# State-space stream: B rows through one PSUM bank and a product in two halves, with four decay halves in place of three

## The chip, the cores and the metric

One core of one Trainium2 chip runs the whole kernel. The metric is the device time of one execution in microseconds, as a median of several runs.

## The reference, cut to what matters

The program is a chain of eight blocks (attention, experts, a local transformer) over a residual stream of 2 batches x 1024 tokens x 128 features, with a layer norm around each. The change touches the seventh alone, a bidirectional Mamba block. For each direction it computes:

```
xp = silu(causal_dw_conv(x @ W_in[:, :Di] + b, conv_w, conv_b));  z = (x @ W_in + b)[..., Di:]
dt, Bm, Cm = split(xp @ W_xproj)                  # R, N and N columns; Di = 256, N = 16
delta = softplus(dt @ W_dt + b_dt);  A = -exp(A_log)
dA = exp(delta[..., None] * A)
dBx = delta[..., None] * Bm[:, :, None, :] * xp[..., None]
h = dAt * h + dBxt;   y_t = einsum('bdn,bn->bd', h, ct)     # over the 1024 tokens in order
out = x + ((y + xp * Dp) * silu(z)) @ W_out + b_out
```

The two directions are then mixed by a sigmoid gate.

## The kernel before, in words

`mamba_stream` (L2571) works through J = 4 sequences (2 directions x 2 batches), numbered j = 0 to 3. Each has K = 32 rounds, k = 0 to 31: 2 chunks of 128 channels x 16 states n. Round g = 32 j + k handles one state of one chunk over all 1024 tokens, channels on partitions, tokens along the free dimension, in two halves of 512. Each round is made by four engines:

- TensorE, `spread(g)` (L2751): two bf16 matmuls with a selecting matrix copy row n of B onto all 128 partitions, into the two PSUM banks `bspread` (L2759). It waits until the product of the round before has read them (`in_done`).
- VectorE, `enter(g)` (L3066): one product of 1024 elements, B times delta times x, into one of six `state` buffers (L3073).
- ScalarE, `fade(g, half)` (L2919): the decay exp(delta A) of a half into one of three PSUM banks `decay` (L2926). It waits until the scan that used the bank three halves before is done.
- VectorE, `scan(g, half)` (L3076): the recurrence h = decay x h + state over 512 tokens, in place (L3082).
- GpSimd: the product of the state with row n of C (L3044). The SP queue loads that row onto all partitions from DRAM, three buffers (L2656).
- TensorE, `accumulate(g - 5)` (L2763): adds the result over the 16 states with two fp32 matmuls by the identity into the PSUM banks `yacc` (L2768). When k modulo 16 is 3 it does this for two rounds at once, and when it is 4 for none.

The order on each engine is written out by hand. VectorE: scan half 0 of g, product of g + 1, scan half 1 of g. TensorE: `spread`, `accumulate`, then the round's front work. Front work is the preparation of the next sequence and the end of the one before, dealt out over the rounds, at most two 128x512 fp32 matmuls in one (`turn`, `conv`, `project`, `gate_in`, `bc_rows`, `lag`, L2790 to L2834). All of it goes through one PSUM bank, `front`, which `claim` lets TensorE write when ScalarE has kept the unit before. ScalarE, in round k: `fade(g, 0)`, the keep of this round's front unit (none, one or two activations that read the bank), `fade(g, 1)`, and in some rounds a step on kept data. These are silu (L2863, L2877) after rounds 8, 11, 17 and 28 (10 and 28 in the last sequence), and the two activations of softplus (L2902, L2904) after rounds 24 and 30, and after round 2 of sequence 0. Front units with a keep stand in rounds 0, 1, 4, 5, 6, 7, 8, 11, 14, 17, 18, 20, 21, 23, 24, 26, 27 and 28. Two activations of keep stand in 18, 20, 21, 23, 24 and 26.

At the end of each 16 rounds VectorE runs `close` (L3086): two steps that add the skip path to `yacc`, and two products with the gate (L3091, L3097). It stands after scan half 1 of rounds 18 and 2, which makes it the work between rounds 19 and 20, and 3 and 4, in the terms of the product that precedes it.

PSUM has eight banks: three of decay, two of B, two of y, one of front.

Of the kernel before, what the change touches and what calls it, by code (L numbers as in the profile page):

```python
# [18 lines left out]
ALU = mybir.AluOpType  # L19
# [8 lines left out]
BANK = 512  # L28
# [2337 lines left out]
DI, NS, RANK, TAPS = 256, 16, 64, 4  # L2366
# [204 lines left out]
def mamba_stream(nc, m, s, w, U, negA, Wconv, Wd, corr, outT, crows):  # L2571
# [3 lines left out]


    K, J = NCH * NS, 2 * BATCH
    STATES, ROWS, DECAYS, LAG, AHEAD = 6, 3, 3, 5, 12
    PAD = TAPS - 1
    spare = (s + 1) % 2 * WPART[0] + WIDTHS[s + 1]  # L2580
    assert spare + (NCH + 3) * SEQ <= WCOLS
# [2 lines left out]
    at = s % 2 * WPART[0] + sum(n for _, _, n in PACKS[s][:-2])  # L2584
    assert [name for name, _, _ in PACKS[s][-2:]] == ["WinT", "WxT"]
    rows = m.weights[:, at:at + SEQ]
    with Phase(nc, "stream") as ph:
# [8 lines left out]
        crow_more = m.XN[:].rearrange("p (a t) n -> p a (t n)", a=2)  # L2596
        back = U[:, 0:TPB, :]
        decay = ph.ps("decay", DECAYS)
        bspread = ph.ps("bspread", 2)
        yacc = ph.ps("yacc", 2)  # L2600
        front = ph.ps("front", 1)
        (pad_clear, pick_done, select_done, front_done, front_kept, conv_ready, gate_ready, rest_done, mid_done,
# [10 lines left out]
        def part(half):  # L2613
            return slice(half * BANK, (half + 1) * BANK)
# [17 lines left out]
        def bank(n):  # L2632
            if n > AHEAD:
                return front[:, 0, :]
            return (front[:, 0, :], yacc[:, 0, :], yacc[:, 1, :], bspread[:, 0, :], bspread[:, 1, :], decay[:, 0, :],
                    decay[:, 1, :], decay[:, 2, :])[(n - 1) % 8]

        def delta_of(j, ch):
            return delta[:, (NCH * j + ch) % 3, :]
# [22 lines left out]
        def _(pe):  # L2662
# [85 lines left out]
                                            start=True, stop=True)  # L2748
                return last

            def spread(g):  # L2751
                if g == 0:
                    pe.wait_ge(front_kept, AHEAD)
                    pe.wait_ge(select_done, 1)
                if g % K == 0:
                    pe.wait_ge(lo_done, g // K + 1)
                pe.wait_ge(in_done, g)
                for half in range(2):
                    last = nc.tensor.matmul(bspread[:, half, :], select[:, g % NS, :], BC3[:, g // K % 2, part(half)],  # L2759
                                            start=True, stop=True)  # L2760
                last.then_inc(b_done, 1)

            def accumulate(g):  # L2763
                pe.wait_ge(hc_done, g + 1)
                if g % NS == 0:
                    pe.wait_ge(skipped, 2 * (g // NS))
                for half in range(2):
                    last = nc.tensor.matmul(yacc[:, half, :], m.ident[:], state[:, g % STATES, part(half)],  # L2768
                                            start=(g % NS == 0), stop=(g % NS == NS - 1))
                last.then_inc(y_used, 1)  # L2770
# [10 lines left out]
                    lag(0, ch, half, range(NCH))  # L2781
            for g in range(J * K):
                j, k, n = g // K, g % K, g // K + 1
                spread(g)
                if k % NS == 3 and g >= K // 2:
                    accumulate(g - LAG)
                    accumulate(g - LAG + 1)
                elif k % NS != 4 and g >= LAG:
                    accumulate(g - LAG)
                if n < J:  # L2790
                    if k in (0, 1):
                        turn(n, k)
                    if k == 2:
                        conv(n, 0, 0, (0, 1))
                    if k == 4:
                        conv(n, 0, 0, (2, 3))
                    if k in (5, 6) and j >= 1:
                        project(j - 1, k - 5)
                    if k in (7, 8):
                        gate_in(j, 0, k - 7)  # L2800
                    if k == 9:
                        conv(n, 1, 0, (0, 1))
                    if k in (10, 11):
                        conv(n, 1, 0, (k - 8,))
                    if k == 12:
                        conv(n, 0, 1, (0, 1))
                    if k in (13, 14):
                        conv(n, 0, 1, (k - 11,))
                    if k == 15:
                        conv(n, 1, 1, (0, 1))  # L2810
                    if k in (16, 17):
                        conv(n, 1, 1, (k - 14,))
                    if k == 18:
                        bc_rows(n, 0)
                    if k == 20:
                        bc_rows(n, 1)
                    if k == 21:
                        lag(n, 0, 0, (0, 1))
                    if k in (22, 23):
                        lag(n, 0, 1, (k - 22,))  # L2820
                    if k == 24:
                        lag(n, 1, 0, (0, 1))
                    if k in (25, 26):
                        lag(n, 1, 1, (k - 25,))
                else:
                    if k in (5, 6):
                        half = 6 - k
                        project_rows(j - 1, half, claim(count(j, f"O{half}"))).then_inc(front_done, 1)
                    if k in (7, 8):
                        flip_rows(k - 7, claim(count(j, f"F{k - 7}"))).then_inc(front_done, 1)  # L2830
                    if k in (9, 10):
                        gate_in(j, 0, k - 9)
                if k in (27, 28):
                    gate_in(j, 1, k - 27)  # L2834
# [2 lines left out]
            for half in (1, 0):  # L2837
                project_rows(J - 1, half, decay[:, half, :]).then_inc(out_done, 1)
            pe.wait_ge(back_kept, 1)
            flip_rows(0, bspread[:, 0, :]).then_inc(flip_done, 1)  # L2840
            pe.wait_ge(own_back, 1)
            flip_rows(1, bspread[:, 1, :]).then_inc(flip_done, 1)

        @block.scalar
        def _(act):
# [217 lines left out]

        @block.vector
        def _(dve):
            def enter(g):  # L3066
                j, ch = g // K, g % K // NS
                if g >= STATES:
                    dve.wait_ge(y_used, g - STATES + 1)
                dve.wait_ge(b_done, g + 1)  # L3070
                if g % NS == 0:
                    dve.wait_ge(du_ready, NCH * j + ch + 1)
                nc.vector.tensor_tensor(state[:, g % STATES, :], bspread[:].rearrange("p a t -> p (a t)"),  # L3073
                                        du[:, j % 2, ch, :], ALU.mult).then_inc(in_done, 1)

            def scan(g, half):  # L3076
                dve.wait_ge(in_done, g + 1)
                dve.wait_ge(dec_done, 2 * g + half + 1)
                h = state[:, g % STATES, :]
                if half == 1:  # L3080
                    dve.wait_ge(scan_done, 2 * g + 1)
                nc.vector.tensor_tensor_scan(h[:, part(half)], decay[:, (2 * g + half) % DECAYS, :], h[:, part(half)],  # L3082
                                             0.0 if half == 0 else h[:, BANK - 1:BANK], ALU.mult,
                                             ALU.add).then_inc(scan_done, 1)

            def close(j, ch):  # L3086

                dve.wait_ge(y_used, NS * (NCH * j + ch + 1))
                for half in range(2):
                    c = NCH * (j // BATCH) + ch  # L3090
                    nc.vector.scalar_tensor_tensor(out=du[:, j % 2, ch, part(half)], in0=xc[:, j % 2, ch, part(half)],  # L3091
                                                   scalar=w["D"][:, c:c + 1], in1=yacc[:, half, :], op0=ALU.mult,
                                                   op1=ALU.add).then_inc(skipped, 1)
                dve.wait_ge(gate_ready, NCH * j + ch + 1)
                for half in range(2):
                    dve.wait_ge(skipped, 2 * (NCH * j + ch) + half + 1)
                    nc.vector.tensor_tensor(du[:, j % 2, ch, part(half)], du[:, j % 2, ch, part(half)],  # L3097
                                            sz[:, ch, part(half)], ALU.mult).then_inc(gated, 1)
            enter(0)
            for g in range(J * K):  # L3100
                j, k = g // K, g % K
                scan(g, 0)
                if g + 1 < J * K:
                    enter(g + 1)
                scan(g, 1)
                if k == 18:
                    close(j, 0)
                if k == 2 and j >= 1:
                    close(j - 1, 1)
            close(J - 1, 1)  # L3110
            dve.wait_ge(out_done, 2)
            nc.vector.tensor_copy(back[:, 0:4, :].rearrange("p t n -> p (t n)"), decay[:, 0, :]).then_inc(own_back, 1)
            for half in range(2):
                dve.wait_ge(flip_done, half + 1)
                at = (BATCH - 1) * SEQ + half * BANK
                nc.vector.scalar_tensor_tensor(out=outT[:, 1, at:at + BANK], in0=bspread[:, half, :],
                                               scalar=w["bout"][:, 1:2], in1=m.HT[:, at:at + BANK], op0=ALU.add,
                                               op1=ALU.add).then_inc(fin, 1)

# [345 lines left out]
```

## Time and profile before

| | us |
|---|---|
| median of 3 runs | 3512.82 (3512.61 to 3522.46) |
| the profiled execution's own time | 3514.36 |
| its span, first to last instruction | 3512.5 |
| TensorE busy | 2958.9 (84%) |
| VectorE busy | 2109.7 (60%) |
| ScalarE busy | 1599.9 (46%) |
| GpSimd busy | 719.0 (20%) |
| stream: first product to last scan's end | about 2703 to 3211 |

The shares are over the whole span, of which the stream is a seventh. What the change does is read in the stream alone. A row's time in brackets is the idle time of that engine just before the instruction, with what ended it. "x2" merges neighbouring instructions; an fp32 matmul has two records. The column PEclk is the granted clock of TensorE as a share of 2.4 GHz.

### The profile page before, as it was taken

The numbers are of one execution on the slowest core, as the hardware profiler recorded it, in microseconds if no ns is written. First come the engines' busy times: TensorE is split into PE (matmuls) and PEld (weight loads), VectorE is DVE, ScalarE is ACT, GpSimd is POOL, SyncE is SP. The second block draws the span as 40 slices with busy tenths as digits, with TensorE's granted clock in tenths as the row PEclk, the third lists the DMA queues.
The fourth block names the chain that finished last, engine by engine and source line by source line (L and its number), as shares of the span: only waits on it lengthen the run. The fifth ranks groups of instructions, "written<-read, shape, count | busy, mean of one in ns | idle before, by whom it ended". The sixth has DMA issues, their size and how long they took to land. (4 is left out here: it accounts for less than half of the span.)

```text
span 3512.5 us, 55646 instructions
## 1 busy us (share of the span) xinstructions
PE 2958.9 (84%) x21716; PEld 1853.4 (53%) x21716; DVE 2109.7 (60%) x4387; ACT 1599.9 (46%) x3123; POOL 719.0 (20%) x500
## 2 busy tenths in 40 slices
PE   8995678788789997999999979879886888876698
PEld 5663355556556664555655556556552333333465
DVE  3338877763543335555455556646645998898545
ACT  5325466653332224444344446636536666653222
POOL 3102000000000000000000015515413776774100
PEclk9775799988889998999999989999997999999699
DMA  1000000000100001000000000000002343332000
GB/s 48 1 1 3 2 2 2 2 2 1 73 25 1 1 1 51 1 1 1 1 1 1 1 26 1 1 1 1 1 1 76 132 138 121 132 138 72 1 1 12
DMA packets 22581, 94.68 MB, mean 27 GB/s; under 512 B 2288, under 2 KB 4464, under 8 KB 21552
## 3 DMA queue, kind: packets, MB, share of 16 engines
q1 hardware_dynamic: 22320, 91.12, 7.5%
q8 instruction: 173, 2.83, 0.3%
q14 instruction: 88, 0.72, 0.1%
HBM read 89.80 MB, written 1.31 MB: 26 GB/s over the span
## 5 line engine op out<-in xcount | busy, mean ns | idle before, releaser
L971 DVE TENSOR_REDUCE heads_halfmax<-heads_qmajor 128x1 f32<-128x512 f32 x512 | 316.1, 682 | 84.1 <-PE heads_qmajor L842 78.3
L220 POOL TENSOR_TENSOR norm_rstd<-norm_rstd,neghalf 128x4 f32<-128x4 f32 x60 | 61.1, 1018 | 1377.7 <-DVE norm_rstd L177 1377.7
L3082 DVE TENSOR_TENSOR_SCAN stream_state<-stream_decay,stream_state 128x512 f32<-128x512 f32 x256 | 308.3, 1235 | 33.5 <-ACT stream_decay L2926 33.4
L2768 PE MATMUL stream_yacc<-stream_state,ident 128*128 128x512 f32 x512 | 258.7, 634 | 0.4 <-POOL stream_state L3044 0.4
L1730 DVE TENSOR_REDUCE many_negmax<-many_score 128x1 f32<-128x1024 f32 (+7 forms) x256 | 189.6, 752 | 100.0 <-PE many_score L1608 98.4
L1416 PE MATMUL swiglu_gate_up<-HT,weights 128*128 128x512 f32 x512 | 242.5, 596 | 0.0
L1681 ACT ACTIVATE many_probsT<-many_ring 128x512 f32<-128x512 f32 x192 | 104.4, 578 | 302.0 <-PE many_ring L1616 301.7
L938 ACT ACTIVATE heads_probs<-heads_kmajor 128x1024 f32<-128x1024 f32 x184 | 185.1, 1028 | 118.8 <-PE heads_kmajor L854 117.2
L3044 POOL TENSOR_TENSOR stream_state<-XN,stream_state 128x1024 f32<-128x1024 f32 x85 | 200.5, 2361 | 102.9 <-DVE stream_state L3082 102.4
L2926 ACT ACTIVATE stream_decay<-weights,mamba_negA 128x512 f32<-128x512 f32 x256 | 170.8, 686 | 110.8 <-DVE stream_state L3082 108.3
L1692 ACT ACTIVATE many_probs<-many_score,many_negmax 128x1024 f32<-128x1024 f32 (+7 forms) x256 | 189.0, 741 | 70.5 <-DVE many_negmax L1730 70.4
L1462 DVE TENSOR_TENSOR swiglu_hidden<-swiglu_gate_up,swiglu_silu 128x512 f32<-128x512 f32 x128 | 88.4, 691 | 203.6 <-PE swiglu_gate_up L1416 182.4
L1439 ACT ACTIVATE swiglu_silu<-swiglu_gate_up 128x512 f32<-128x512 f32 x128 | 76.4, 597 | 254.0 <-PE swiglu_gate_up L1416 254.0
L842 PE MATMUL heads_qmajor<-heads_kT,heads_qT 48*128 48x512 bf16 x512 | 110.6, 428 | 90.9 <-DVE heads_halfmax L971 89.4
L3073 DVE TENSOR_TENSOR stream_state<-stream_bspread,stream_du 128x1024 f32<-128x1024 f32 x128 | 153.2, 1197 | 45.8 <-POOL stream_du L3020 38.7
L1616 PE MATMUL many_ring<-ident,many_probs 128*128 128x128 f32 x1152 | 164.0, 279 | 16.0 <-ACT many_probsT L1681 15.8
L1632 PE MATMUL many_ring<-many_probsT,many_v 128*64 128x128 f32 x2304 | 153.8, 278 | 25.9 <-DVE many_probsT L1735 12.7
L2759 PE MATMUL stream_bspread<-stream_BC,stream_select 128*128 128x512 bf16 x256 | 83.4, 410 | 101.1 <-DVE stream_state L3073 94.0
L1426 PEld LDWEIGHTS swiglu_down<-weights,swiglu_hidden 128*128 128x128 f32 x1024 | 134.3, 191 | 64.5 <-issue 60.2
L1604 PE MATMUL many_score<-many_kT,many_qT 64*128 64x512 f32 (+3 forms) x768 | 161.5, 525 | 1.2 <-ACT many_probs L1692 1.2
L2089 ACT ACTIVATE local_probs<-local_score,local_negmax,loc_norms 128x192 f32<-128x192 f32 x256 | 127.5, 508 | 68.0 <-DVE local_negmax L2104 67.9
L2768 PEld LDWEIGHTS stream_yacc<-stream_state,ident 128*128 128x128 f32 x512 | 104.0, 203 | 93.8 <-issue 75.9
(497 smaller groups left out, 6390.3 us busy)
## 6 DMA issues: line engine op xcount, KB each, us to landing
XN<-mamba_crows SPq DMA_DIRECT2D x85, 512.0 KB, 3.7
stream_crow<-mamba_crows SPq DMA_DIRECT2D x43, 512.0 KB, 3.6
weights<-in_w_dram SPq DMA_DIRECT2D x1, 6148.0 KB, 18.4
weights<-in_w_dram SPq DMA_DIRECT2D x1, 4274.0 KB, 13.1
weights<-in_w_dram SPq DMA_DIRECT2D x1, 3296.0 KB, 10.9
weights<-in_w_dram SPq DMA_DIRECT2D x1, 2112.0 KB, 7.5
weights<-in_w_dram SPq DMA_DIRECT2D x1, 2102.0 KB, 8.4
weights<-in_w_dram SPq DMA_DIRECT2D x1, 2048.0 KB, 8.4
```

The costliest lines, as they stand in the source:

```text
L938: nc.scalar.activation(probs_of(k).rearrange("p (a n) -> p a n", a=2), kmajor[:, at:at + 2, :], ACT.Exp, scale=SC).then_inc(exp_done, 1)
L971: nc.vector.tensor_reduce(halfmax[:, g % 2, at, h % 2:h % 2 + 1], qmajor[:, (2 * n + j) % 3, :], AX, ALU.max).then_inc(max_done, 1)
L1416: nc.tensor.matmul(gate_up[:, 2 * (n % 2) + k, :], wt[:, at:at + P], m.HT[:, tc * BANK:(tc + 1) * BANK], start=True, stop=True).then_inc(g ...
L1604: nc.tensor.matmul(score_of(n, h)[:, at:to], qT[DH * h:DH * (h + 1), g % 2, i * P:(i + 1) * P], kT[DH * h:DH * (h + 1), g % 2, at:to], sta ...
L1616: last = nc.tensor.transpose(ring[:, k % 2, x % 4 * P:(x % 4 + 1) * P], probs[:, n % 3, x * P:(x + 1) * P], m.ident[:])
L1632: last = nc.tensor.matmul(ring[DH * h:DH * (h + 1), k % 2, 0:P], v[:, g % 2, kb, DH * h:DH * (h + 1)], probsT[:, n % 2, x * P:(x + 1) * P] ...
L1692: nc.scalar.activation(probs[:, n % 3, h * wide:(h + 1) * wide], score_of(n, h)[:, 0:wide], ACT.Exp, bias=negmax[:, n % 3, h:h + 1], accum ...
L1730: nc.vector.tensor_reduce(negmax[:, n % 3, h:h + 1], score_of(n, h)[:, 0:(UNITS[n][1] + 1) * P], AX, ALU.max, negate=True).then_inc(negmax ...
L2768: last = nc.tensor.matmul(yacc[:, half, :], m.ident[:], state[:, g % STATES, part(half)], start=(g % NS == 0), stop=(g % NS == NS - 1))
L2926: nc.scalar.activation(decay[:, h % DECAYS, :], delta_of(j, ch)[:, part(half)], ACT.Exp, scale=negA[:, a:a + 1]).then_inc(dec_done, 1)
L3044: nc.gpsimd.tensor_tensor(state[:, g % STATES, :], crow_of(g), state[:, g % STATES, :], ALU.mult).then_inc(hc_done, 1)
L3082: nc.vector.tensor_tensor_scan(h[:, part(half)], decay[:, (2 * g + half) % DECAYS, :], h[:, part(half)], 0.0 if half == 0 else h[:, BANK - ...
```

## The change

`bspread` becomes one bank and `decay` four. `spread` makes one half of a B row at a time and is called twice in a round, ahead of `accumulate` and behind it; each half waits until the half product before it has read the bank. `enter` makes half a product. VectorE's order becomes scan half 0 of g, half product 0 of g + 1, scan half 1 of g, half product 1 of g + 1. Ahead of the first scan it makes both half products of round 0. Front work stays behind the last `spread` of the round. The first twelve front units and the last flips use other banks.

```diff
-    STATES, ROWS, DECAYS, LAG, AHEAD = 6, 3, 3, 5, 12
+    STATES, ROWS, DECAYS, LAG, AHEAD = 6, 3, 4, 5, 12
-        bspread = ph.ps("bspread", 2)
+        bspread = ph.ps("bspread", 1)
...
-            def spread(g):
-                if g == 0:
+            def spread(g, half):
+                if (g, half) == (0, 0):
                     pe.wait_ge(front_kept, AHEAD)
                     pe.wait_ge(select_done, 1)
-                if g % K == 0:
+                if g % K == 0 and half == 0:
                     pe.wait_ge(lo_done, g // K + 1)
-                pe.wait_ge(in_done, g)
-                for half in range(2):
-                    last = nc.tensor.matmul(bspread[:, half, :], select[:, g % NS, :], BC3[:, g // K % 2, part(half)],
-                                            start=True, stop=True)
-                last.then_inc(b_done, 1)
+                pe.wait_ge(in_done, 2 * g + half)
+                nc.tensor.matmul(bspread[:, 0, :], select[:, g % NS, :], BC3[:, g // K % 2, part(half)], start=True,
+                                 stop=True).then_inc(b_done, 1)
...
-                spread(g)
+                spread(g, 0)
                 if k % NS == 3 and g >= K // 2:
                     accumulate(g - LAG)
                     accumulate(g - LAG + 1)
                 elif k % NS != 4 and g >= LAG:
                     accumulate(g - LAG)
+                spread(g, 1)
                 if n < J:
...
-            def enter(g):
+            def enter(g, half):
...
-                dve.wait_ge(b_done, g + 1)
+                dve.wait_ge(b_done, 2 * g + half + 1)
...
-                nc.vector.tensor_tensor(state[:, g % STATES, :], bspread[:].rearrange("p a t -> p (a t)"),
-                                        du[:, j % 2, ch, :], ALU.mult).then_inc(in_done, 1)
+                nc.vector.tensor_tensor(state[:, g % STATES, part(half)], bspread[:, 0, :],
+                                        du[:, j % 2, ch, part(half)], ALU.mult).then_inc(in_done, 1)
...
-            enter(0)
+            for half in range(2):
+                enter(0, half)
             for g in range(J * K):
                 j, k = g // K, g % K
-                scan(g, 0)
-                if g + 1 < J * K:
-                    enter(g + 1)
-                scan(g, 1)
+                for half in range(2):
+                    scan(g, half)
+                    if g + 1 < J * K:
+                        enter(g + 1, half)
```

## Rows read from the trace of the kernel before

**Rows 1.** Busy time by engine in one stretch of the stream (columns in the first line)

```profile
core 0: us, PE busy (x) PEld busy (x) DVE busy (x) ACT busy (x) POOL busy (x), PEclk, DMA share, GB/s
...
2830.00:2955.00 125.00, 106.30 (x277) 46.53 (x276) 113.30 (x102) 77.35 (x105) 87.49 (x38) 0.94 0.39 131
```

**Rows 2.** Groups of VectorE in the stream: busy us, mean ns, idle before

```profile
L3073 DVE TENSOR_TENSOR stream_state<-stream_bspread,stream_du 128x1024 f32<-128x1024 f32 x128 | 153.2, 1197 | 45.8 <-POOL stream_du L3020 38.7 <-PE stream_bspread L2759 7.1
```

**Rows 3.** Waits in the stream: total us, times, longest

```profile
ACT stream_decay L2926 <- DVE stream_state L3082: 108.3, 87, 4.4
...
DVE stream_state L3082 <- ACT stream_decay L2926: 33.4, 24, 3.7
```

**Rows 4.** Timeline, round 16 into 17 of sequence 0 (start us, us, engine)

```profile
2759.86 1.20 DVE L3073 TENSOR_TENSOR stream_state<-stream_bspread,stream_du 128x1024 f32<-128x1024 f32 x1
...
2760.98 2.38 DVE L3082 TENSOR_TENSOR_SCAN stream_state<-stream_decay,stream_state 128x512 f32<-128x512 f32 x2
...
2761.16 0.59 PE L2759 MATMUL stream_bspread<-stream_BC,stream_select 128*128 128x512 bf16 x2
...
2761.59 1.88 PE L2768 MATMUL stream_yacc<-stream_state,ident 128*128 128x512 f32 x4
...
2763.28 1.20 DVE L3073 TENSOR_TENSOR stream_state<-stream_bspread,stream_du 128x1024 f32<-128x1024 f32 x1
2763.31 1.02 PE L2690 MATMUL stream_front<-stream_UT,mamba_Wconv 128*128 128x512 f32 x2
```

**Rows 5.** Timeline, keep, decay and scans about round 17 of sequence 1

```profile
2894.62 0.69 ACT L2858 ACTIVATE stream_xc<-stream_front,mamba_corr 128x512 f32<-128x512 f32 x1 [1.39 <-PE stream_front L2690]
...
2895.21 0.68 ACT L2926 ACTIVATE stream_decay<-weights,mamba_negA 128x512 f32<-128x512 f32 x1
...
2898.08 1.27 DVE L3082 TENSOR_TENSOR_SCAN stream_state<-stream_decay,stream_state 128x512 f32<-128x512 f32 x1
...
2900.37 1.22 DVE L3082 TENSOR_TENSOR_SCAN stream_state<-stream_decay,stream_state 128x512 f32<-128x512 f32 x1 [1.03 <-ACT stream_decay L2926]
```

**Rows 6.** Timeline, the softplus step about round 24 of sequence 0

```profile
2795.78 0.69 ACT L2896 ACTIVATE stream_du<-stream_front,weights 128x512 f32<-128x512 f32 x1 [1.41 <-PE stream_front L2722]
...
2796.94 0.69 ACT L2926 ACTIVATE stream_decay<-weights,mamba_negA 128x512 f32<-128x512 f32 x1
...
2798.11 1.27 DVE L3082 TENSOR_TENSOR_SCAN stream_state<-stream_decay,stream_state 128x512 f32<-128x512 f32 x1
...
2803.08 1.22 DVE L3082 TENSOR_TENSOR_SCAN stream_state<-stream_decay,stream_state 128x512 f32<-128x512 f32 x1 [3.70 <-ACT stream_decay L2926]
```

**Rows 7.** Timeline, sequence 1: waits about rounds 9, 22, 28, 29 and 31

```profile
2867.24 1.22 DVE L3082 TENSOR_TENSOR_SCAN stream_state<-stream_decay,stream_state 128x512 f32<-128x512 f32 x1 [1.47 <-ACT stream_decay L2926]
...
2915.43 0.59 PE L2759 MATMUL stream_bspread<-stream_BC,stream_select 128*128 128x512 bf16 x2
2916.13 1.23 DVE L3073 TENSOR_TENSOR stream_state<-stream_bspread,stream_du 128x1024 f32<-128x1024 f32 x1 [0.61 <-PE stream_bspread L2759]
...
2941.85 1.23 DVE L3073 TENSOR_TENSOR stream_state<-stream_bspread,stream_du 128x1024 f32<-128x1024 f32 x1 [0.98 <-PE stream_bspread L2759]
...
2950.10 1.22 DVE L3082 TENSOR_TENSOR_SCAN stream_state<-stream_decay,stream_state 128x512 f32<-128x512 f32 x1 [2.42 <-ACT stream_decay L2926]
...
2957.51 1.22 DVE L3082 TENSOR_TENSOR_SCAN stream_state<-stream_decay,stream_state 128x512 f32<-128x512 f32 x1 [0.46 <-ACT stream_decay L2926]
```

**Rows 8.** Timeline, products and TensorE around the close; last row: sequence 2, round 4

```profile
2771.26 1.20 DVE L3073 TENSOR_TENSOR stream_state<-stream_bspread,stream_du 128x1024 f32<-128x1024 f32 x1
...
2778.35 1.19 DVE L3073 TENSOR_TENSOR stream_state<-stream_bspread,stream_du 128x1024 f32<-128x1024 f32 x1
...
2779.60 1.04 PE L2759 MATMUL stream_bspread<-stream_BC,stream_select 128*128 128x512 bf16 x2 [4.76 <-DVE stream_state L3073]
...
2780.43 3.62 PE L2768 MATMUL stream_yacc<-stream_state,ident 128*128 128x512 f32 x4
...
2977.25 0.60 PE L2759 MATMUL stream_bspread<-stream_BC,stream_select 128*128 128x512 bf16 x2 [3.54 <-DVE stream_state L3073]
```

**Rows 9.** A 128x512 product from a PSUM bank, in another block

```profile
L1462 DVE TENSOR_TENSOR swiglu_hidden<-swiglu_gate_up,swiglu_silu 128x512 f32<-128x512 f32 x128 | 88.4, 691 | 203.6 <-PE swiglu_gate_up L1416 182.4 <-ACT swiglu_silu L1439 21.2
```

More of the change, by code:

```diff
@@ L2634, in bank @@
                 return front[:, 0, :]
-            return (front[:, 0, :], yacc[:, 0, :], yacc[:, 1, :], bspread[:, 0, :], bspread[:, 1, :], decay[:, 0, :],
-                    decay[:, 1, :], decay[:, 2, :])[(n - 1) % 8]
+            return (front[:, 0, :], yacc[:, 0, :], yacc[:, 1, :], bspread[:, 0, :], decay[:, 0, :], decay[:, 1, :],
+                    decay[:, 2, :], decay[:, 3, :])[(n - 1) % 8]
         def delta_of(j, ch):
@@ L2839, in _ @@
             pe.wait_ge(back_kept, 1)
-            flip_rows(0, bspread[:, 0, :]).then_inc(flip_done, 1)
+            flip_rows(0, decay[:, 2, :]).then_inc(flip_done, 1)
             pe.wait_ge(own_back, 1)
-            flip_rows(1, bspread[:, 1, :]).then_inc(flip_done, 1)
+            flip_rows(1, decay[:, 3, :]).then_inc(flip_done, 1)
         @block.scalar
@@ L3069, in enter @@
                     dve.wait_ge(y_used, g - STATES + 1)
-                dve.wait_ge(b_done, g + 1)
+                dve.wait_ge(b_done, 2 * g + half + 1)
                 if g % NS == 0:
                     dve.wait_ge(du_ready, NCH * j + ch + 1)
-                nc.vector.tensor_tensor(state[:, g % STATES, :], bspread[:].rearrange("p a t -> p (a t)"),
-                                        du[:, j % 2, ch, :], ALU.mult).then_inc(in_done, 1)
+                nc.vector.tensor_tensor(state[:, g % STATES, part(half)], bspread[:, 0, :],
+                                        du[:, j % 2, ch, part(half)], ALU.mult).then_inc(in_done, 1)
             def scan(g, half):
-                dve.wait_ge(in_done, g + 1)
+                dve.wait_ge(in_done, 2 * g + half + 1)
                 dve.wait_ge(dec_done, 2 * g + half + 1)
@@ L3115, in _ @@
                 at = (BATCH - 1) * SEQ + half * BANK
-                nc.vector.scalar_tensor_tensor(out=outT[:, 1, at:at + BANK], in0=bspread[:, half, :],
+                nc.vector.scalar_tensor_tensor(out=outT[:, 1, at:at + BANK], in0=decay[:, 2 + half, :],
                                                scalar=w["bout"][:, 1:2], in1=m.HT[:, at:at + BANK], op0=ALU.add,
```

## The prediction

> **What bounds the kernel now.** I read the stretch table first: in a sequence of the stream with front work VectorE is busy 113 of 125 us, and TensorE, busy 106, is close behind [rows 1]. The 128 rounds give VectorE 128 products of 1.197 us [rows 2] and 256 scans, and the eight closes four small steps each. The waits [rows 3] put 33.4 us in 24 waits down to ScalarE's decay halves; TensorE's B rows cost less. So VectorE sets the end, and what it waits for is paid in full. GpSimd, 87.5 of 125 us [rows 1], has room in every round.
>
> An undisturbed round [rows 4] takes 3.42 us from product to product (2759.86 to 2763.28): 1.12 from product to scan, 1.15 for each scan (2.30 for the pair). In it TensorE starts B 0.10 us after the product's end (2761.16 against 2761.06), needs 0.43 for its two banks and 1.72 for the accumulation, and only then (2763.31) begins the round's front work: 0.86 for one matmul, 1.72 for two. The product to come needs B only 2.2 us after the last one, so TensorE has room.
>
> Rows 5 tell why ScalarE is late: in round 17 it waits 1.39 us for TensorE's front bank, keeps it (0.59), makes decay half 1 of the round (ends 2895.89), loads a table, does silu, loads the table back, and makes the next half 4.38 us later. The scan of half 1 starts at 2898.08, so the lead is 2.19; the next scan, due 1.15 later, waits: 4.48 - 2.19 - 1.15 = 1.14 (the trace: 1.03, after the scan's own tail). What ScalarE lacks is not a free decay bank but an early front bank, which stands before that half in its order. The softplus step [rows 6] is the same: TensorE 1.41 us awaited, lead 0.48 (2798.11 against 2797.63), then 5.35 us without a half, and 3.70 of wait.
>
> **The change, part by part.**
>
> *Order of the round.* VectorE now goes scan, half product, scan, half product. TensorE has one B bank, so it needs the end of half product 1 of the last round, makes B 0, accumulates, waits for half product 0, makes B 1, and then does the front work. All of it now hangs on a product that stands one scan later than before. I count from that product's end. VectorE needs 1.07 + 0.60 + 1.15 = 2.82 us to the next half product 1; TensorE has B 1 usable at 0.08 + 0.215 + 1.72 + 0.50 = 2.52 (0.50: one matmul of 0.375, the pair's 0.59 less 0.215, and 0.11 to VectorE, as between B's end and the late product in rows 7). Room: 0.30. Front work starts at 2.23, as before (2.20), but scan half 1 of the round is due at 5.17 (three scans, three half products, less the 0.08 by which records overlap), where it was due at 6.76 (four scans, two products). ScalarE's lead in a round with one front matmul and one keep falls from 2.19 to 0.62; with two matmuls it is -0.24, with two matmuls and two keeps -0.81.
>
> *The product halved.* A whole one costs 1.12 of VectorE's time. A half, by the 0.96 elements a ns behind the row (1.12 us for 1024 elements, 0.05 over), is 0.58 to 0.62; the nearest row is a 128x512 product from a PSUM bank, 0.691 long [rows 9], which would be 0.61 with 0.08 of overlap. I take 0.60: 128 x 0.08 = **+10**. Ends: 0 (halves cost half) and 128 x (2 x 0.691 - 1.197) = +24. The Trainium skill (Perfetto Trace Analysis, Optimizing Scalar/DVE Operations) speaks against halving: it gives each VectorE instruction on PSUM about 125 ns of overhead, where the row shows 0.05 left of it between neighbours. By it this term would be an estimated 16 us and not 10.
>
> *The fourth decay bank.* ScalarE may run one half further ahead. That helps where nothing waits for TensorE: after the softplus step in rounds 30 (0.46 us lost, three times [rows 7]) and as much once in the first sequence. **-2**.
>
> *Silu rounds* (8, 11, 17, 28 of the three first sequences, 10 and 28 of the last, 14 in all). Between half 1 and the next scan a half product now stands, 1.75 instead of 1.15: the wait becomes 4.48 - 0.62 - 1.75 = 2.1, in all 29.5. Before, those waits were 0.99 to 2.42 each, and 0.98 more for B at half clock about each round 28: 7.0 in sequence 1 [rows 5, 7], as in 2, 6.5 in 0, 2.2 in the last, in all 22.8. **+7**.
>
> *Softplus in round 24* (3 times): 0.85 on half 1, then 5.45 - 1.75 = 3.7 less 0.1: 4.45 against 3.70. **+2**.
>
> *After the close in round 19.* The close takes 3.67 us (2771.26 to 2778.35, less 3.42) [rows 8]. Before, round 20 had B already and did its front work beside it. Now B 1 of round 20, and all front work behind it on TensorE's queue, waits for a half product that is behind the close. TensorE idles some 5 us. After an idle of 4.76 there it ran at half clock, 1.2 GHz: 1.04 us for two B banks, 3.62 for an accumulation [rows 8]. At half clock B, two front matmuls, two keeps and the half end 0.76 + 0.43 + 3.44 + 0.30 + 1.04 + 0.69 + 0.10 = 6.76 after half product 0 starts; the scan is due at 4.1: 2.65. Round 21 adds about 1.0 (two keeps and TensorE's backlog). 3.65 against 1.2 (what rounds 21 to 23 lost on average; 0.61 of it is the wait in rows 7), 3 times: **+7.5**. At full clock 2.65 would be 0.6, and round 21 some 0.3.
>
> *After the close in round 3 of sequences 1 and 2.* The same with one keep and the convolution's small correction: 2.6, then 0.7 and 0.35 in rounds 5 and 6 (two matmuls each). Before: none; after an idle of 3.54 there the clock was still 2.4 GHz, 0.60 for two B banks [rows 8]. **+7.5**; at full clock 0.45 in place of 2.6.
>
> *Double accumulation* (k of 16 equal 3). It takes 2 x 1.72 = 3.44 and stands between B 0 and B 1: B 1 is 1.4 late, 1.8 behind a two-matmul round. In round 19 of the first three sequences the longer wait for silu hides it; in round 3 of sequences 1 to 3 and round 19 of the last nothing does: 1.8 + 1.8 + 1.4 + 1.4, less two waits of 0.19: **+6**.
>
> *The rest.* The first two half products stand ahead of the first scan with one B between: +1. The last sequence after its closes, at half clock with an accumulation between the Bs: +2. The SP queue's C rows and GpSimd's multiply follow the scans as before, and six state buffers leave the product free of the accumulation: 0. The tail uses decay banks 2 and 3 in place of B's, both free then: 0.
>
> Sum: 10 - 2 + 7 + 2 + 7.5 + 7.5 + 6 + 3 = **+41**. From the profiled execution's 3514.4: 3555; the median of the runs lies 1.5 lower, so **3553.5**. Own range: at the bottom product halves at nothing and full clock after the closes, 41 - 10 - 8 - 5 = +18; at the top +14 for the halves and up to 1.1 in each of three rounds 26, should TensorE's 3.4 us of idle there cost its clock: +58. That is 3531 to 3571.
>
> **The rivals.**
>
> *Faster: the bank was what ScalarE lacked.* In the trace ScalarE also waits 108.3 us for scans [rows 3], which speaks for it. If those waits are the ones that make it late, a fourth bank gives 1.75 us to each of the 24: the six above that (3.70 and 2.42) keep 7.9 together, the rest vanish, -25; with +10 and +1 the kernel comes to 3498. It decides if decay half 1 of rounds 8, 11, 17 and 24 waits for a bank and not for front work. Against it: rows 5 and 6 name TensorE just ahead of both, and no scan. 8%.
>
> *No change:* both in part, the longer silu waits covered by TensorE running ahead in the closes, 3513 within 10. It would need front work to start as early against the scans as now, against the order of the program. 6%.
>
> *Much slower: TensorE misses its second visit in every round.* The room of 0.30 is a difference of small steps. If B 1 comes 0.3 later than I reckon in some 90 rounds with front work, VectorE waits 0.3 more in each: +27 on my sum, 3580. For: a two-matmul round already takes 3.87 of TensorE against VectorE's 3.50. Against: all steps of the chain are in rows 4 and 7, and rows 4 repeat to 0.01 us over most rounds. 13%.
>
> My own case: 73%.
>
> **Chances.** About 0.3% (10.5 us) is what a measurement of this kernel tells from no change. Slower 0.86 (mine and the last rival), same 0.06, faster 0.08. The range, 3528 to 3580, holds my case and part of the slowest.
>
> The Trainium skill (TensorE: Matmul & The Clock Gate, HAM oscillation) says that a TensorE left idle between bursts starts each burst cold, which is what both after-close terms assume. The row with 4.76 us of idle agrees, the one with 3.54 does not show it; without it the sum would be an estimated 13 us smaller.
>
> **What would show each step.** Right: half products of 0.66 to 0.69, pitched 0.60 behind a scan; TensorE's row ahead of the keep in rounds 8, 11, 17; ScalarE's share of VectorE's waits up from 33 to about 60 us, waits for B of 1.4 to 1.8 in rounds 3; rounds 20 and 4 at half clock with a wait of 2 to 3 on scan half 1; a plain round of 3.50. Wrong: waits on decays that fall below 20 us; ScalarE idle for a scan just ahead of a silu; a whole period of sequence 1 (now about 130) that does not reach 135.

## The result, and the profile after

The changed kernel takes 3559.4 us (median of 4 runs, 3549.9 to 3562.0) against 3512.7 (3511.3 to 3522.5): 1.0122 times as long, 95% interval 1.0096 to 1.0148. The medians differ by 46.7 us, the interval is 34 to 52; forecast were 3553.5 and +41.

One caution ahead of the traces. Executions of one kernel differ by up to 10 us or more in the blocks ahead of the stream, whose code is the same. The profiled execution of after came to its first product at 2696.0 us, that of before at 2703.3. So I compare the stream by itself, from the first product to the start of the last scan: 506.8 us before, 547.9 after, **+41.1**. Each of these is one execution, and they do not show where the other 5.6 us of the medians' difference lie.

VectorE's groups in the stream, after (busy us, mean ns, idle before):

```profile
L3081 DVE TENSOR_TENSOR_SCAN stream_state<-stream_decay,stream_state 128x512 f32<-128x512 f32 x256 | 318.2, 1243 | 50.7 <-ACT stream_decay L2925 50.2
L3072 DVE TENSOR_TENSOR stream_state<-stream_bspread,stream_du 128x512 f32<-128x512 f32 x256 | 170.6, 666 | 65.0 <-POOL stream_du L3019 38.7 <-PE stream_bspread L2758 18.9 <-remote 5.5
```

Against [rows 2] the products are twice as many at 0.666 us, and they wait 18.9 + 5.5 us for B, where it was 7.1 (the 5.5 put down to "remote" stand in the same places). Against [rows 3] the waits for ScalarE rose:

```profile
ACT stream_decay L2925 <- DVE stream_state L3081: 54.1, 44, 5.0
DVE stream_state L3081 <- ACT stream_decay L2925: 50.2, 36, 3.5
```

ScalarE's own waits for a scan fell from 108.3 to 54.1 us, and VectorE's for ScalarE rose from 33.4 to 50.2. So ScalarE stood less often for want of a bank and was late all the same. The round of the kernel after, where [rows 4] and [rows 5] stood: timeline, rounds 16 to 18 of sequence 1:

```profile
2902.09 0.39 PE L2758 MATMUL stream_bspread<-stream_BC,stream_select 128*128 128x512 bf16 x1
2902.32 1.88 PE L2766 MATMUL stream_yacc<-stream_state,ident 128*128 128x512 f32 x4
2903.08 0.66 DVE L3072 TENSOR_TENSOR stream_state<-stream_bspread,stream_du 128x512 f32<-128x512 f32 x1
2903.67 1.27 DVE L3081 TENSOR_TENSOR_SCAN stream_state<-stream_decay,stream_state 128x512 f32<-128x512 f32 x1
2904.04 0.38 PE L2758 MATMUL stream_bspread<-stream_BC,stream_select 128*128 128x512 bf16 x1
2904.25 1.02 PE L2690 MATMUL stream_front<-stream_UT,mamba_Wconv 128*128 128x512 f32 x2
...
2905.31 0.69 ACT L2857 ACTIVATE stream_xc<-stream_front,mamba_corr 128x512 f32<-128x512 f32 x1 [4.96 <-PE stream_front L2690]
...
2905.90 0.68 ACT L2925 ACTIVATE stream_decay<-weights,mamba_negA 128x512 f32<-128x512 f32 x1
...
2907.15 1.27 DVE L3081 TENSOR_TENSOR_SCAN stream_state<-stream_decay,stream_state 128x512 f32<-128x512 f32 x1
...
2911.06 1.22 DVE L3081 TENSOR_TENSOR_SCAN stream_state<-stream_decay,stream_state 128x512 f32<-128x512 f32 x1 [2.05 <-ACT stream_decay L2925]
```

Product to scan is 0.59 (2903.08 to 2903.67). ScalarE stands idle 4.96 us for the front bank, and its decay half ends at 2906.58, 0.57 ahead of its scan, where it was 2.19. The wait behind silu is 2.05, where it was 1.03. And the close in round 3 of sequence 1:

```profile
2841.72 3.60 PE L2766 MATMUL stream_yacc<-stream_state,ident 128*128 128x512 f32 x8
...
2845.64 0.69 DVE L3072 TENSOR_TENSOR stream_state<-stream_bspread,stream_du 128x512 f32<-128x512 f32 x1 [1.68 <-PE stream_bspread L2758]
2846.25 1.39 DVE L3090 SCALAR_TENSOR_TENSOR stream_du<-stream_xc,weights,stream_yacc 128x512 f32<-128x512 f32 x2
...
2847.56 1.28 DVE L3096 TENSOR_TENSOR stream_du<-stream_du,weights 128x512 f32<-128x512 f32 x2
...
2850.62 0.61 PE L2758 MATMUL stream_bspread<-stream_BC,stream_select 128*128 128x512 bf16 x1 [3.84 <-DVE stream_state L3072]
2851.02 3.62 PE L2690 MATMUL stream_front<-stream_UT,mamba_Wconv 128*128 128x512 f32 x4
...
2855.41 0.69 DVE L3072 TENSOR_TENSOR stream_state<-stream_bspread,stream_du 128x512 f32<-128x512 f32 x1 [1.95 <-PE stream_bspread L2758]
```

The double accumulation makes the second B late (1.68). TensorE then idles 3.84 us through the close and comes back at half clock (granted 0.50 from 2850.6 to 2855), so two front matmuls take 3.62 us in place of 1.88, and the B behind them is late by 1.95.

### The profile page after: what moved, and what is told of

It is laid out like the page before. It is cut to its first block and busy times, and to the rows that moved or that the text cites. A ratio compares the mean times of both kernels' runs of the same rounds, so it can differ in the third digit from the quotient of the medians.

```text
span 3548.0 us, 55876 instructions
## 1 busy us (share of the span) xinstructions
PE 2957.0 (83%) x21695; PEld 1844.7 (52%) x21716; DVE 2113.9 (60%) x4515; ACT 1595.6 (45%) x3123; POOL 719.2 (20%) x500
## 5 line engine op out<-in xcount | busy, mean ns | idle before, releaser
L3081 DVE TENSOR_TENSOR_SCAN stream_state<-stream_decay,stream_state 128x512 f32<-128x512 f32 x256 | 318.2, 1243 | 50.7 <-ACT stream_decay L2925 50.2
L2766 PE MATMUL stream_yacc<-stream_state,ident 128*128 128x512 f32 x512 | 249.6, 615 | 2.2 <-DVE stream_state L3072 2.1
L3072 DVE TENSOR_TENSOR stream_state<-stream_bspread,stream_du 128x512 f32<-128x512 f32 x256 | 170.6, 666 | 65.0 <-POOL stream_du L3019 38.7
L2758 PE MATMUL stream_bspread<-stream_BC,stream_select 128*128 128x512 bf16 x235 | 96.9, 412 | 126.4 <-DVE stream_state L3072 126.4
L2925 ACT ACTIVATE stream_decay<-weights,mamba_negA 128x512 f32<-128x512 f32 x256 | 166.6, 683 | 54.6 <-DVE stream_state L3081 54.1
L2758 PEld LDWEIGHTS stream_bspread<-stream_BC,stream_select 128*128 128x128 bf16 x256 | 25.7, 101 | 260.4 <-DVE stream_state L3072 239.0
```

Of the source, the lines that this page charges most:

```text
L2925: nc.scalar.activation(decay[:, h % DECAYS, :], delta_of(j, ch)[:, part(half)], ACT.Exp, scale=negA[:, a:a + 1]).then_inc(dec_done, 1)
L3072: nc.vector.tensor_tensor(state[:, g % STATES, part(half)], bspread[:, 0, :], du[:, j % 2, ch, part(half)], ALU.mult).then_inc(in_done, 1)
```

## The experiments

Stream times are from the profile of each, one execution, from first product to last scan; ratios are of the times to the kernel before on the same chip. For e1 to e4 its median there was 3517.5, for e5 to e7 3513.6.

**e1: the halved product alone.** `enter` issues two instructions, one behind the other, for two banks. The waits count half products, and each scan waits for its own half; nothing else moves.

```diff
...
-                nc.vector.tensor_tensor(state[:, g % STATES, :], bspread[:].rearrange("p a t -> p (a t)"),
-                                        du[:, j % 2, ch, :], ALU.mult).then_inc(in_done, 1)
+                for half in range(2):
+                    nc.vector.tensor_tensor(state[:, g % STATES, part(half)], bspread[:, half, :],
+                                            du[:, j % 2, ch, part(half)], ALU.mult).then_inc(in_done, 1)
...
```

> The kernel before with the product in two instructions back to back, two banks of B, nothing moved. My theory (the loss is mostly the order on TensorE's queue, the halves cost 0.07 us a round): stream longer by 8 to 10 us, time about 3522. Rival A (the 256 VectorE instructions in place of 128 are most of the loss): longer by 24 or more, 3537 and up.

Measured: 1.0028 (1.0015 to 1.0042), that is 5 to 15 us on the whole kernel; stream 512.4, +5.6, where 8 to 10 were expected. A round is 3.485 instead of 3.42, +8.3 over 128, of which 3.5 come back as shorter waits for ScalarE (29.9 us). Rival A falls: the halves by themselves are less than a seventh of the loss in the stream.

**e2: half products between the scans, two B banks.** TensorE still makes both halves of B in one visit, and the ring of decays has three banks.

```diff
...
-                pe.wait_ge(in_done, g)
+                pe.wait_ge(in_done, 2 * g)
...
-                scan(g, 0)
-                if g + 1 < J * K:
-                    enter(g + 1)
-                scan(g, 1)
+                for half in range(2):
+                    scan(g, half)
+                    if g + 1 < J * K:
+                        enter(g + 1, half)
```

> As e1, with the half products between the scans as in the changed kernel, but both B banks made at once, three decay banks. My theory: front work still hangs on a product that stands one scan later, so the silu waits are about 2.1 us (14 times), the softplus waits about 4.3; no second visit of TensorE, so no wait for B in rounds 3 and no idle TensorE through the close: plus 23 us against before, 3536. Rival B (the single B bank and TensorE's second visit are the loss, not the place of the product): only the halves' price, plus 9, 3522.

Measured: 1.0107 (1.0086 to 1.0128), stream 541.9, +35.1. A typical silu wait, round 18:

```profile
2773.72 1.22 DVE L3082 TENSOR_TENSOR_SCAN stream_state<-stream_decay,stream_state 128x512 f32<-128x512 f32 x1 [2.05 <-ACT stream_decay L2926]
```

That is the wait of the changed kernel to a hundredth (2.06 there), with two B banks and one visit. Rival B falls: where the product stands, and with it the front work, makes the wait. Against e1, which has the same instructions, the new order costs 29.5 us. My own sum of +23 was too low by 12, as it had no wait for B: VectorE waited 18.1 us for it, 7.1 before. In this order one scan stands between the half product that frees the two banks and the next that needs them, not two, and each of the 15 waits came while TensorE ran in part at half clock (granted 0.55 to 0.82 from its last longer idle to the late product).

**e3: the changed kernel, decays round three banks.** The ring's modulus and the wait in `fade` and `scan` are 3, the fourth bank lies idle.

> The changed kernel with decay halves going round three of its four banks. My theory: the fourth bank is worth 2 us, so 3561 to 3562, silu waits unchanged at 2.05. Rival C (the fourth bank earns back 10 us or more of what the rest loses): 3570 or more.

Measured: 1.0136 (1.0113 to 1.0159), stream 547.9 as with four banks. ScalarE's waits for a scan grew from 54.1 to 76.0 us, VectorE's for ScalarE stayed at 50.4. The fourth bank is worth nothing here that the stream shows; rival C falls, and so does my 2 us.

**e4: the changed kernel, front work between the B visits.**

```diff
                 spread(g, 0)
+                [front work of the round]
                 if k % NS == 3 and g >= K // 2:
                     accumulate(g - LAG)
-                    accumulate(g - LAG + 1)
-                elif k % NS != 4 and g >= LAG:
-                    accumulate(g - LAG)
                 spread(g, 1)
-                [front work of the round]
+                if k % NS == 3 and g >= K // 2:
+                    accumulate(g - LAG + 1)
+                elif k % NS != 4 and g >= LAG:
+                    accumulate(g - LAG)
```

> The changed kernel with the round's front work between the two B visits and the accumulation behind the second (of a double one, one half stays ahead of it). My theory: front work starts 1.9 us earlier, the silu waits fall from 2.05 to about 0.2, the softplus waits from 4.3 to about 2.6, closes no longer leave TensorE idle ahead of front work: 3502, 55 below the changed kernel. Rival B (single bank and second visit): TensorE does the same work in the same two visits, so it stays at 3545 or above.

Measured: 1.0015 (0.9999 to 1.0031), stream 509.1, which is 38.8 below the changed kernel with the same instructions, where 55 were expected. Timeline, round 18 (silu) and round 21 of sequence 0:

```profile
2774.51 1.22 DVE L3082 TENSOR_TENSOR_SCAN stream_state<-stream_decay,stream_state 128x512 f32<-128x512 f32 x1 [0.28 <-ACT stream_decay L2926]
...
2783.29 0.39 PE L2758 MATMUL stream_bspread<-stream_BC,stream_select 128*128 128x512 bf16 x1 [2.49 <-DVE stream_state L3073]
2785.06 0.61 PE L2758 MATMUL stream_bspread<-stream_BC,stream_select 128*128 128x512 bf16 x1 [1.38 <-DVE stream_state L3073]
2785.46 3.62 PE L2722 MATMUL stream_front<-stream_xc,mamba_Wd 128*128 128x512 f32 x4
...
2789.62 0.69 DVE L3073 TENSOR_TENSOR stream_state<-stream_bspread,stream_du 128x512 f32<-128x512 f32 x1 [1.71 <-PE stream_bspread L2758]
```

Silu waits are 0.27 to 0.40 (0.2 expected), softplus waits 2.61 (2.6 expected), and with one accumulation of the pair behind the second visit no B is late any more in rounds 3 of sequences 1 to 3 and 19 of the last. What fell short of the forecast stands in the last rows: after idles (here 2.49 and 1.38 about one short matmul) TensorE ran at 1.2 GHz (granted 0.50 from 2785 to 2789), and the B behind two front matmuls came 1.71 late; so it is about rounds 5 and 21 of every sequence, by 0.99 to 1.71, and, at 1.3, in two of the rounds 26. All waits for B were 21.0 us.

**e5: the kernel before, front work ahead of the accumulation.** The block with the calls of `accumulate` moves below the front work in TensorE's program; nothing else changes.

> The kernel before, with the round's front work ahead of the accumulation on TensorE's queue and nothing else. My theory (front work's place against the scans sets ScalarE's lead): front work starts 1.7 us earlier, silu waits of 1.0 to 2.4 fall to 0 to 0.5, the softplus wait from 3.70 to about 2, TensorE idles less and the half-clock waits before rounds 22 and 28 shrink: stream 24 us shorter than before, about 482 from first product to last scan. Rival (ScalarE lacks banks, not front work): no change, 507.

Measured: 3492.9 against 3513.6, 0.9936 (0.9923 to 0.9950), stream 480.1, -26.7. Silu and the scan half 1 of round 17 of sequence 0, before:

```profile
2766.95 1.06 ACT L2863 ACTIVATE stream_xc<-stream_xc 128x1024 f32<-128x1024 f32 x1
...
2767.82 1.27 DVE L3082 TENSOR_TENSOR_SCAN stream_state<-stream_decay,stream_state 128x512 f32<-128x512 f32 x1
```

The same place in e5, timeline of rounds 17 and 18:

```profile
2767.00 2.39 DVE L3082 TENSOR_TENSOR_SCAN stream_state<-stream_decay,stream_state 128x512 f32<-128x512 f32 x2
...
2767.59 1.88 PE L2710 MATMUL stream_front<-stream_xc,weights 128*128 128x512 f32 x4
2768.08 1.06 ACT L2863 ACTIVATE stream_xc<-stream_xc 128x1024 f32<-128x1024 f32 x1
...
2769.30 1.88 PE L2768 MATMUL stream_yacc<-stream_state,ident 128*128 128x512 f32 x4
2769.31 1.20 DVE L3073 TENSOR_TENSOR stream_state<-stream_bspread,stream_du 128x1024 f32<-128x1024 f32 x1
2770.42 2.39 DVE L3082 TENSOR_TENSOR_SCAN stream_state<-stream_decay,stream_state 128x512 f32<-128x512 f32 x2
```

Silu of round 17 starts 2.34 us ahead of the round's scan half 1 (2768.08 to 2770.42), where it was 0.87 before (2766.95 to 2767.82), and no scan waits. In all VectorE waits 9.2 us for ScalarE, of it 2.28, 2.28 and 1.68 at the softplus of the three rounds 24, and 6.0 us for B.

**e6: e5, and the two activations of softplus in two rounds.** Exp stays after round 24, Ln goes after 25 (29 and 30 for the second chunk), and GpSimd's two steps behind the first go one round later.

> e5, with the two activations of softplus in two rounds (Exp after round 24 and 29, Ln after 25 and 30), GpSimd's two steps one round later. My theory: no wait of more than 0.5 us for ScalarE is left, 5 to 6 us below e5, about 476. Rival (the softplus wait is set by TensorE's clock or B): as e5.

Measured: 0.9926 (0.9913 to 0.9939), stream 476.6, -30.2 against before; waits for ScalarE 3.7 us in all. The longest left is 0.68, in rounds 28, where at most 0.5 was expected. The gain on e5 was 3.5, not 5 to 6: waits for ScalarE fell by 5.5, but those for B grew from 6.0 to 7.6. At 3488.7 against 3513.6 it is the lowest here, though its interval (0.9913 to 0.9939) overlaps that of e5, so the runs do not tell the two apart; the stream of one execution each does.

**e7: the changed kernel, front work ahead of the second B visit in rounds 4 and 20 alone.** One run.

> The changed kernel with front work ahead of the second B visit in the two rounds after a close (k modulo 16 equal 4) alone. My theory: those rounds' front work runs beside the close again; the waits on B and on scan half 1 in rounds 20, 21 and 4, 5 (3.2 and 2.8 us a close) shrink to the half-clock wait for B of about 1.7: 5 us less in the stream, about 543. Silu and softplus waits stay. Rival (TensorE's idle alone sets it): unchanged, 548.

Measured: stream 544.5, 3.4 below the changed kernel, but not where it was expected. Rounds 19 to 22 of the first three sequences, from product to product, took 60.1 us together and take 60.2; rounds 3 to 6 of sequences 1 and 2 took 41.5 and take 40.6. Behind the close of round 19 in sequence 0 the waits were 1.70, 0.58 and 0.67; they became 1.71, 0.95 and 0.88. The other 2.5 us came in rounds 26 to 31 and 0, which the edit does not touch. So the expectation fails in the main: the front work beside the close moved the waits and hardly shortened them, and TensorE still ran at half clock behind it (granted 0.50 in the 4.55 us ahead of the late B). What the close itself costs by TensorE's idle and what by the order stays open.

## Why the prediction was right

What makes silu and softplus late is shown from both sides: e2 has the long waits without the single bank, e4 loses them with it, and e5 shortens them in the kernel before by one step of order. e1 prices the halves, and e4 takes away the waits behind the double accumulation. The terms behind the closes are read from the trace after alone; e7 did not bear out my account of them. The terms, by the trace after less the trace before:

| term | forecast | measured |
|---|---|---|
| product in halves | +10 | +8.3 |
| silu rounds, 14 | +7 | +6.3 |
| softplus, round 24 | +2 | +2.0 |
| after the close of round 19, three | +7.5 | +5.5 |
| after the close of round 3, two | +7.5 | +5.8 |
| double accumulation, four | +6 | +5.6 |
| fourth bank | -2 | 0 (e3) |
| last sequence after its closes | +2 | +2.9 |
| start, rounds 0 to 5 | +1 | +4 |
| rounds 26, and 30 to 0 | 0 | +7 |
| the closes themselves | 0 | -6 |
| sum | +41 | +41 |

The halves: a round is 3.48 or 3.49, not 3.50; a half product takes 0.585 of VectorE's time. Silu: 2.01 to 2.17 against 2.1. Softplus: 0.77 + 3.50 against 0.85 + 3.6. Double accumulation: 1.68, 1.68, 1.30 and 1.30 against 1.8 and 1.4. The estimate from the Trainium skill (Perfetto Trace Analysis, Optimizing Scalar/DVE Operations), 16 us for the halves, is not what e1 shows: 8.3. The slowest rival, a second visit missed in every round, would have shown in plain rounds; these stayed at 3.485.

That the sum came out to a microsecond is luck. The two terms behind the closes were 3.7 us too large together, and three more steps missed: one that the prediction put at nothing cost 7, one that it had too small cost 3 more, and one that it did not have gave 6 back.

*Rounds 30 to 0, and the fourth bank.* The bank earned 0.2 us once: behind softplus in round 30 of the first sequence the next round took 3.70 us with it and 3.92 in e3. In the next two sequences that wait was gone without it, as B was late first, and at the start e3 has no wait there either. What came instead, in the last three sequences, is a half clock of TensorE. Behind the longer silu wait of round 28 TensorE idled 1.75 and 1.38 us about one short matmul; in sequence 1 the trace lacks the record of that matmul and shows 3.52. B then came 0.64 to 1.14 us late in round 30, and once the next half product waited 1.44 for the accumulation to free its state buffer. Apart from the closes, the prediction had such a half clock for round 26 only, as the top of its range; there it came after 3.19 us of idle and cost 0.95, 0.95 and 1.8.

*The start* was sized too small. The front matmuls of rounds 2 and 4 of sequence 0, before and then after:

```profile
2707.76 2.52 PE L2690 MATMUL stream_front<-stream_UT,mamba_Wconv 128*128 128x512 f32 x4
...
2714.22 1.88 PE L2690 MATMUL stream_front<-stream_UT,mamba_Wconv 128*128 128x512 f32 x4
```

```profile
2703.74 3.62 PE L2690 MATMUL stream_front<-stream_UT,mamba_Wconv 128*128 128x512 f32 x4
...
2712.46 3.38 PE L2690 MATMUL stream_front<-stream_UT,mamba_Wconv 128*128 128x512 f32 x4
```

TensorE reached full clock during the first pair before, and only late in the second after, so that B behind them came 1.64 and 1.33 late.

*The closes* became shorter, 2.6 to 3.1 us in place of 3.67, which nothing in the prediction had; the last section shows beside what.

Of the signs named beforehand two are off. Waits for ScalarE rose to 50 us, not 60. And in rounds 20 and 4 the wait of 2 to 3 us was to stand on scan half 1; the trace has most of it one step earlier, on the half product, whose B stands behind front work at half clock: 1.70, 1.66 and 1.13 for B and 0.58, 0.61 and 0.78 for ScalarE in the rounds 20, 1.95 for B and nothing, then 1.04 and 0.36, in the rounds 4. The waits for B in rounds 3 are 1.3 to 1.7, a little below the 1.4 to 1.8. The others stand; the period of sequence 1 (round 7 to round 7) grew from 129.7 to 141.0 us, well past the 135 below which the forecast would have been wrong.

## What to carry to other kernels

Read what a producer waits for just ahead of the work that makes it late. ScalarE waited 108 us for a free bank, and a bank was worth nothing. What made it late was the 1.4 us that it waited for TensorE just ahead of the decay half before silu or softplus: with front work earlier (e5) VectorE's waits for ScalarE fell from 33.4 to 9.2 us. Where engines run hand-written orders, count from the event that an engine's round hangs on to the due time of what it makes, for the old and the new order: a shift of one scan (1.15 us) cost 29.5 us (e2 against e1), the 128 instructions that it came with 5.6. And on a queue that does both urgent and deferrable work, as TensorE's does with front work and an accumulation that six buffers cover, the urgent goes first: that alone was worth 27 us here.

## What the runs showed that I had not expected

An idle of TensorE does not by its length alone tell the clock after it. Before, 3.54 us in the close of round 3 left 2.4 GHz [rows 8]. After, 3.19 us about round 25 were followed by 1.2 GHz:

```profile
2948.13 0.61 PE L2758 MATMUL stream_bspread<-stream_BC,stream_select 128*128 128x512 bf16 x1 [3.19 <-DVE stream_state L3072]
2948.53 1.91 PE L2722 MATMUL stream_front<-stream_xc,mamba_Wd 128*128 128x512 f32 x2
```

Two front records take 1.91 us there, 1.02 at full clock. Even the same two idles, 1.75 and 1.38 us about one short matmul and behind the same work, had two ends. Round 28 into 29 of sequence 0, and of sequence 2:

```profile
2825.18 0.39 PE L2758 MATMUL stream_bspread<-stream_BC,stream_select 128*128 128x512 bf16 x1 [1.75 <-DVE stream_state L3072]
2826.96 0.39 PE L2758 MATMUL stream_bspread<-stream_BC,stream_select 128*128 128x512 bf16 x1 [1.38 <-DVE stream_state L3072]
2827.18 1.88 PE L2766 MATMUL stream_yacc<-stream_state,ident 128*128 128x512 f32 x4
```

```profile
3106.53 0.39 PE L2758 MATMUL stream_bspread<-stream_BC,stream_select 128*128 128x512 bf16 x1 [1.75 <-DVE stream_state L3072]
3108.30 0.61 PE L2758 MATMUL stream_bspread<-stream_BC,stream_select 128*128 128x512 bf16 x1 [1.38 <-DVE stream_state L3072]
3108.71 3.23 PE L2766 MATMUL stream_yacc<-stream_state,ident 128*128 128x512 f32 x4
```

The gate product of a close (two SBUF operands) takes 0.68 us when GpSimd is idle. Beside GpSimd's product of 2.36 us it ends only behind it. Round 19 of sequence 0, before:

```profile
2773.79 2.35 POOL L3044 TENSOR_TENSOR stream_state<-stream_crow,stream_state 128x1024 f32<-128x1024 f32 x1 [2.20 <-DVE stream_state L3082]
...
2774.86 2.43 DVE L3097 TENSOR_TENSOR stream_du<-stream_du,weights 128x512 f32<-128x512 f32 x2
```

The first of the pair ends at 2776.69, 0.55 us after GpSimd's at 2776.14. In the kernel before this happens in seven closes, after in three, and each time the first gate product ends 0.54 or 0.55 us behind GpSimd's. In round 3 of after GpSimd idled and the pair took 1.28. After's later, staggered scans moved the close away from GpSimd; in round 19 of sequence 1 a part is left:

```profile
2914.20 2.35 POOL L3043 TENSOR_TENSOR stream_state<-XN,stream_state 128x1024 f32<-128x1024 f32 x1 [3.27 <-DVE stream_state L3081]
...
2915.86 1.83 DVE L3096 TENSOR_TENSOR stream_du<-stream_du,weights 128x512 f32<-128x512 f32 x2
```

Here GpSimd ends at 2916.55 and the pair takes 1.83. Over 0.68 each, the stretched gate products come to 7.7 us before and 1.6 after, which is the 6 us that the closes gave back. The products with B (one operand in PSUM) show no such stretch, 1.186 to 1.226 us throughout before. The Trainium skill (SBUF — State Buffer, Who interferes with whom) describes it: a VectorE instruction with two SBUF inputs contends with a GpSimd one that reads SBUF, and the contention is an exclusive lock. The rows agree; no run here isolates it.
